# The linear attention's queries divided behind the product with the context, and the last bias added on GpSimd

**Trace summary.** How to read it: one execution, slowest core, us unless ns; L and a number is a source line. 1 busy time by engine, 2 the same in 40 slices (tenths; PEclk the granted TensorE clock), 3 DMA queues, 4 the chain that set the end, 5 groups by cost and what they waited for, 6 DMA issues and landing times.

```text
span 1089.5 us, 17478 instructions
## 1 busy us (share of the span) xinstructions
PE 1054.6 (97%) x6572; PEld 687.2 (63%) x6572; DVE 733.3 (67%) x1165; ACT 731.8 (67%) x864; POOL 666.1 (61%) x365
## 2 busy tenths in 40 slices
PE   8899999999999998999999999999999999989997
PEld 7665555555655553788886655555655555458986
DVE  4655576666666687976886466675756667687677
ACT  3257787777777788384255777787777777855434
POOL 2059888979788998100103888988879797911000
PEclk9999999999999999999999999999999999999999
DMA  5100210001101001201002120001000001020101
GB/s 169 40 30 20 69 30 31 20 30 33 42 34 31 30 21 59 88 1 49 20 1 88 49 68 30 30 21 30 30 30 20 30 26 34 20 82 6 40 1 39
DMA packets 29951, 41.52 MB, mean 38 GB/s; under 512 B 4102, under 2 KB 22956, under 8 KB 29868
## 3 DMA queue, kind: packets, MB, share of 16 engines
q1 hardware_dynamic: 29836, 40.39, 11.3%
q10 hardware_dynamic: 32, 0.01, 0.0%
HBM read 38.16 MB, written 2.23 MB: 37 GB/s over the span
## 4 chain that ended last, share of the span: by engine, by line
PE 85%; DVE 8%; ACT 3%; issue 2%; DMA 1%; POOL 0%; ACTq 0%; SPq 0%; DVEq 0%
PE ps L1476 19%; PE ps L1436 18%; PE ps L1455 15%; PE ps L1408 9%; PE ps L1489 9%; PE ps L1416 4%; PE ps L1600 4%; PE ps L1465 2%; DVE mpart L841 2%; DVE acc L983 1%; PE ps L1641 1%; PE ps L1387 1%; DVE rec L800 1%; ACT xT L1176 1%; ACT pb L1262 1%
## 5 line engine op out<-in xcount | busy, mean ns | idle before, releaser
L697 POOL TENSOR_TENSOR acc<-acc,pb 128x1024 f32<-128x1024 f32 x176 | 421.6, 2395 | 68.4 <-ACT pb L1262 52.2
L841 DVE TENSOR_REDUCE mpart<-ps 128x1 f32<-128x512 f32 x512 | 328.3, 684 | 188.8 <-PE ps L1436 187.7
L1262 ACT ACTIVATE pb<-ps 128x1024 f32<-128x1024 f32 x256 | 261.9, 1023 | 131.8 <-PE ps L1455 130.6
L1223 ACT COPY ps<-mb 128x1024 f32<-128x1024 f32 x256 | 260.3, 1017 | 28.0 <-DMA mb<-negative_rows 3.9
L1476 PE MATMUL ps<-pb,vn 128*64 128x512 f32 x1024 | 247.5, 605 | 0.6 <-ACT o_raw L1236 0.6
L1436 PE MATMUL ps<-pt 64*128 64x512 f32 x1536 | 234.7, 410 | 6.8 <-DVE mpart L841 5.4
L1436 PEld LDWEIGHTS ps<-pt 64*128 64x128 f32 x1536 | 135.7, 185 | 125.1 <-issue 95.1
L1455 PE MATMUL ps<-pt 64*128 64x512 f32 x1536 | 202.5, 393 | 8.5 <-ACT ps L1223 8.4
L1455 PEld LDWEIGHTS ps<-pt 64*128 64x128 f32 x1536 | 145.4, 185 | 51.9 <-ACT ps L1223 19.3
L549 POOL TENSOR_TENSOR rstd<-veps,nhalf 128x4 f32<-128x4 f32 x16 | 18.1, 1132 | 204.2 <-DVE veps L772 204.1
L1476 PEld LDWEIGHTS ps<-pb,vn 128*64 128x64 f32 x1024 | 62.4, 136 | 114.7 <-issue 76.7
(11 more groups left out here) (172 smaller groups left out, 1561.7 us busy)
## 6 DMA issues: line engine op xcount, KB each, us to landing
mb<-negative_rows SPq DMA_DIRECT2D x32, 512.0 KB, 3.7
wraw<-in_L_cond_W_qkv_dram SPq DMA_DIRECT2D x32, 128.0 KB, 2.4
wvraw<-in_L_cond_W_qkv_dram SPq DMA_DIRECT2D x16, 128.0 KB, 3.7
negative_rows<-negT SPq DMA_DIRECT2D x128, 1.0 KB
Wof<-in_L_cond_W_out_dram SPq DMA_DIRECT2D x2, 1024.0 KB, 6.0
W1s<-in_L_cond_W_dram SPq DMA_DIRECT2D x2, 1024.0 KB, 5.0
W2s<-in_L_cond_W_dram SPq DMA_DIRECT2D x2, 1024.0 KB, 7.6
xs<-in_x_dram SPq DMA_DIRECT2D x4, 256.0 KB, 5.6
```

The source lines that it names most:

```text
L697: g_.tensor_tensor(acc[:, c, :, :], other, pb[:, s % 4, :, :], ALU.add).then_inc(presum_done, 1)
L841: v.tensor_reduce(mpart[:, h * TPC + t, kc:kc + 1], ring[bank], AX.X, ALU.max).then_inc(ring_free[bank], 1)
L1223: a.copy(st[S % 2], mb[:, S // TT % NC, :, :]).then_inc(fill_done, 1)
L1262: a.activation(pb[:, s % 4, :, :], st[s % 2], ACT.Exp, scale=DH ** -0.5).then_inc(exp_done, 1)
```

**Timings so far.**

| what | value |
|---|---|
| time, median of three | 1090.7 us |
| profiled execution: its time, its span | 1091.48 us, 1089.5 us |
| PE busy | 1054.6 us (97%) |
| DVE, ACT, POOL busy | 733.3, 731.8, 666.1 us |
| TensorE's granted clock, mean | 0.997 of full speed |
| chain that ended last: PE, DVE, ACT | 85%, 8%, 3% |

**Task.**

```python
xn = layer_norm(x, norm_g, norm_b)
q = (xn @ Wq + bq).reshape(B, T, H, dh)      # B 2, T 1024, H 16, dh 16
k = (xn @ Wk + bk).reshape(B, T, H, dh)
v = (xn @ Wv + bv).reshape(B, T, H, dh)
q = jax.nn.softmax(q, axis=-1)
k = jax.nn.softmax(k, axis=1)
ctx = jnp.einsum('bnhd,bnhl->bhdl', k, v)
y = jnp.einsum('bnhd,bhdl->bnhl', q, ctx).reshape(B, T, D)
scale, shift = jnp.split(jax.nn.silu(emb) @ emb_W + emb_b, 2, axis=-1)
h = layer_norm(y, sn_g, sn_b) * (1.0 + scale) + shift
h = jax.nn.silu(h) @ out_W + out_b
return x + gate_msa * h
```

**Modification.** The queries stay undivided when they are turned. VectorE takes the product with the context out of PSUM and multiplies it by the reciprocal of the sums on the way to Y (`take_linear`), in place of ScalarE's copy; four banks hold the products instead of two. The queries of the first half are turned ahead of the context's product, those of the second half behind it. On VectorE both halves are taken and measured before the rows of either are scaled. The addition of the last bias goes from VectorE to GpSimd, where it stands behind the third normalisation. In the second batch the second half's xh is turned ahead of the first output product, into two other banks. The first sum of the queries stands behind all the additions of the bias. The declarations of the semaphores are left out.

```diff
@@ -338,7 +338,10 @@
 
         def lnT_ps(b, k, h, j):
 
-            return ps[:, (6 if (b, k, h) == (0, 0, 1) else 4) + j, :]
+            return ps[:, (6 if (b, k, h) in ((0, 0, 1), (B - 1, 3, 1)) else 4) + j, :]
+
+        def ya_ps(t):
+            return ps[:, (2, 3, 0, 1)[t % 4], 0:D]
 
         qv_ps = [ps[:, t if t < 4 else 4 + t % 2, :] for t in range(TT)]
 
@@ -710,6 +713,11 @@
                         split_w(b + 1, 1)
                     if k == 1:
                         layer_norm(b, 2)
+                pool.wait_ge(gbias_done, 3 * b + 3)
+                pool.wait_ge(xhat_done, (ln_seq(b, 2) + 1) * 2)
+                for n in range(4):
+                    g_.tensor_tensor(xs[:, 2 * n:2 * n + 2, :], xs[:, 2 * n:2 * n + 2, :],
+                                     gbias[:, :, :].to_broadcast([P, 2, D]), ALU.add).then_inc(bias_part, 1)
                 layer_norm(b, 3)
 
 
@@ -720,7 +728,7 @@
             for s, n in ((exp_done, EXP_CREDIT), (pv_done, PV_CREDIT), (st_full, ST_CREDIT),
                          (presum_done, PRESUM_CREDIT), (sum_full, SUM_CREDIT), (ring_free[0], 1), (ring_free[1], 1), (ring_free[2], 1), (ring_free[3], 1),
                          (ring_free[4], 1), (o_free, 1), (norm_done, 1), (resid_done, Y_CREDIT),
-                         (qv_done, 4), (ya_done, 2)):
+                         (qv_done, 4), (ya_done, 4)):
                 dve.sem_inc(s, n)
 
             def first_modulation():
@@ -878,14 +886,10 @@
                 dve.wait_ge(gelu_done, b * 16 + n + 1)
                 v.tensor_tensor(OTl[:, m, cs], OT[:, m, cs], OTh[:, m, cs].bitcast(F32), ALU.subtract).then_inc(gl_done, 1)
 
-            def add_bias(b, k, hs):
+            def add_bias(b, k):
 
                 dve.wait_ge(gbias_done, 3 * b + k + 1)
-                i = v.tensor_tensor(xs[:, hs, :], xs[:, hs, :], gbias[:, :, :].to_broadcast([P, hs.stop - hs.start, D]), ALU.add)
-                if k == 2:
-                    i.then_inc(bias_part, 1)
-                elif hs.stop == TT:
-                    i.then_inc(bias_done, 1)
+                v.tensor_tensor(xs[:, :, :], xs[:, :, :], gbias[:, :, :].to_broadcast([P, TT, D]), ALU.add).then_inc(bias_done, 1)
 
             def split_w1(b):
 
@@ -1051,7 +1055,7 @@
                     if n == 6:
                         split_w2(b)
                     if n == 10:
-                        add_bias(b, 1, slice(0, TT))
+                        add_bias(b, 1)
                     if n in BESIDE_W1:
                         beside(BESIDE_W1[n])
                     if n == LN1_AFTER:
@@ -1089,7 +1093,7 @@
                     q = heads_of(h)
                     dve.wait_ge(qv_done, b * 8 + 4 * h + 4 + 4)
                     v.tensor_reduce(qmx[:, h * 4:h * 4 + 4, :], q, AX.X, ALU.max).then_inc(q_step, 1)
-                    dve.wait_ge(q_step, b * 6 + 3 * h + 1)
+                    dve.wait_ge(q_step, b * 6 + h + 1)
                     v.tensor_tensor(q, q, of_head(qmx, h), ALU.subtract).then_inc(qsub_done, 1)
 
                 def over_sum(h, before):
@@ -1098,8 +1102,15 @@
                     v.tensor_reduce(qsum[:, h * 4:h * 4 + 4, :], q, AX.X, ALU.add).then_inc(q_step, 1)
                     dve.wait_ge(q_step, b * 6 + before + 1)
                     v.reciprocal(qrs[:, h * 4:h * 4 + 4, :], qsum[:, h * 4:h * 4 + 4, :]).then_inc(q_step, 1)
-                    dve.wait_ge(q_step, b * 6 + before + 2)
-                    v.tensor_tensor(q, q, of_head(qrs, h), ALU.mult).then_inc(q_done, 1)
+
+                def take_linear(t):
+
+
+                    dve.wait_ge(q_step, b * 6 + 4 + 2 * (t // 4))
+                    dve.wait_ge(ya_full, b * 8 + t + 1)
+                    v.tensor_tensor(Y[:, t, :].rearrange("p (h d) -> p h d", d=DH1),
+                                    ya_ps(t).rearrange("p (h d) -> p h d", d=DH1),
+                                    qrs[:, t, :].unsqueeze(2).to_broadcast([P, H1, DH1]), ALU.mult).then_inc(ya_done, 1)
 
                 beside(AFTER_W2[0])
                 for t in range(4):
@@ -1117,36 +1128,31 @@
                     v.tensor_tensor(ktmp[:, h:h + 1], kmx[:, h:h + 1], bkc[:, h:h + 1], ALU.add).then_inc(kb_step, 1)
                     dve.wait_ge(kb_step, n + 2)
                     v.tensor_tensor(knb[:, h:h + 1], bkc[:, h:h + 1], ktmp[:, h:h + 1], ALU.subtract).then_inc(kb_step, 1)
-                add_qv_bias(4)
-                add_qv_bias(5)
-                over_sum(0, 1)
-                add_qv_bias(6)
-                add_qv_bias(7)
+                for t in range(4, TT):
+                    add_qv_bias(t)
                 less_max(1)
+                over_sum(0, 2)
                 dve.wait_ge(ke_done, b * 2 + 2)
                 v.reciprocal(krs, ksum).then_inc(krs_done, 1)
                 dve.wait_ge(krs_done, b + 1)
                 for h in range(KD):
-                    if h == 1:
-                        add_bias(b, 2, slice(0, 2))
                     dve.wait_ge(ctx_full, b * 2 + h + 1)
                     v.scalar_tensor_tensor(cm[:, h, :], ps[:, h, 0:P], krs[:, h:h + 1], blockdiag[:, :],
                                            ALU.mult, ALU.mult).then_inc(ctx_done, 1)
                 over_sum(1, 4)
                 for h in range(2):
                     for t in range(4 * h, 4 * h + 4):
-                        dve.wait_ge(ya_done, b * 8 + t + 1 + 2)
+                        take_linear(t)
+                    for t in range(4 * h, 4 * h + 4):
+                        dve.wait_ge(ya_done, b * 8 + t + 1 + 4)
                         tile_statistics(Y, t)
                     statistics(b, 3, h)
+                for h in range(2):
                     scale_rows(b, 3, h, Y)
-                    if h == 0:
-                        add_bias(b, 2, slice(2, 4))
                 for t in range(TT):
                     if t % 2 == 0:
                         dve.wait_ge(bias_part, b * 4 + t // 2 + 1)
                     residual(b, 16, t)
-                    if t in (1, 2):
-                        add_bias(b, 2, slice(2 * t + 2, 2 * t + 4))
 
 
         @block.scalar
@@ -1338,17 +1344,17 @@
                         act.wait_ge(kn_full, b * 4 + h * 2 + c + 1)
                         a.copy(KN[:, c * 4:c * 4 + 4, h * P:(h + 1) * P],
                                ps[:, 2 * h + c, :].rearrange("p (t n) -> p t n", n=P)).then_inc(kn_done, 1)
-                query_exp(1)
-                for c in range(2):
+                def queries_turned(c):
                     for h in range(KD):
                         act.wait_ge(qt_full, b * 4 + c * 2 + h + 1)
                         a.copy(QT[:, h, c * CH:(c + 1) * CH], ps[:, 4 + h, :]).then_inc(qt_done, 1)
-                    if c == 0:
-                        a.activation(small[:, 18 + b:19 + b], ones[:, 0:1], ACT.Silu)
-                    beside(LATE_VALUES[c])
-                    for t in range(4 * c, 4 * c + 4):
-                        act.wait_ge(ya_full, b * 8 + t + 1)
-                        a.copy(Y[:, t, :], ps[:, 2 + t % 2, 0:D]).then_inc(ya_done, 1)
+
+                queries_turned(0)
+                query_exp(1)
+                queries_turned(1)
+                beside(LATE_VALUES[0])
+                a.activation(small[:, 18 + b:19 + b], ones[:, 0:1], ACT.Silu)
+                beside(LATE_VALUES[1])
                 layer_norm(b, 3, ACT.Silu, [0])
                 beside(LATE_VALUES[2])
                 layer_norm(b, 3, ACT.Silu, [1])
@@ -1379,7 +1385,10 @@
 
                 n = ln_seq(b, k) * 2 + h
                 pe.wait_ge(xhat_done, n + 1)
-                if n > 1:
+                if (b, k, h) == (B - 1, 3, 1):
+                    for bank in range(2):
+                        pe.wait_ge(ring_free[bank], RING[b, "end"][bank] + 1)
+                elif n > 1:
                     pe.wait_ge(lnT_done, 2 * n)
                 rows_of = xh_next if k == 0 else xh
                 for j in range(KD):
@@ -1643,6 +1652,8 @@
                     i.then_inc(qv_full, 1)
 
                 def queries_transposed(c):
+
+                    pe.wait_ge(qexp_done, b * 2 + c + 1)
                     for h in range(KD):
                         for t in range(4):
                             n = c * 4 + t
@@ -1676,33 +1687,33 @@
                             i = nc.tensor.transpose(ps[:, 2 * h + c, t * P:(t + 1) * P], KE[:, h, n * P:(n + 1) * P], ident[:, :])
                         i.then_inc(kn_full, 1)
                 pe.wait_ge(qv_done, b * 8 + 8 + 4)
+                queries_transposed(0)
                 for h in range(KD):
                     pe.wait_ge(kn_done, b * 4 + 2 * h + 2)
                     for t in range(TT):
                         i = mm(ps[:, h, 0:P], KN[:, t, h * P:(h + 1) * P], QV[:, t, D + h * P:D + (h + 1) * P],
                                start=(t == 0), stop=(t == TT - 1))
                     i.then_inc(ctx_full, 1)
+                pe.wait_ge(qt_done, b * 4 + 2)
+                queries_transposed(1)
```

(17 more changed lines are left out.)

**Predicted.** In the linear attention's tail, the time each half's rows are ready was taken to bound the kernel. Losses of 2 us (second batch) and about 3 us (first) summed to about 5 us slower: 1096.0 us, 1092.5 to 1101.0.

**After the run.** The changed kernel takes 1097.42 us, the median of six runs (1095.32 to 1100.77), beside 1090.68 us for the kernel before (six runs, 1089.23 to 1090.96). The times of one kernel spread over several microseconds here, so kernels are compared by ratios, and stretches of the traces (the profiled executions) are measured from a mark inside each trace. The profiled execution took 1098.37 us, with a span of 1096.4 us.

A forecast was written before the change was run, and what follows sets the result against it.

The forecast's parts named there:

- VectorE becomes the only worker of the tail, and the first half's rows come late: Linear attention's tail, second batch: first half's rows ready near 1078.6 us instead of 1075.6, second's near 1080.0 instead of 1080.7.
- The delay costs 2 us in the second batch and 3 in the first: Tails: second batch's output products end near 1088.7 us instead of 1086.7; first batch's delay of about 3 us passes through.
- If the clock fell, the products would cost a few microseconds more: TensorE would idle some 6 us before the scaled rows; at 1.2 GHz the products would cost a few us more.
- The bias on GpSimd leaves little on the path: The last bias's addition, moved to GpSimd, was said to leave little on the path; no size was given.
- The table load and the copies held up the old tail: Faster (0.08): if they held up both halves and VectorE's takes overlap better, 1.5 us a batch saved, 1087.7 us.

**Why the prediction was right, and where its sum was not.**

The forecast was 1096.0 us, between 1092.5 and 1101.0, slower; the time is 1097.42 us. The main cause lies in the tail of the linear attention (from the first turning of a batch's exponentiated keys, their transposition on TensorE, to the start of its last residual addition): the tails of the two batches became 4.93 and 2.65 us longer. The loss has two parts, and both come from work put in a row on VectorE. VectorE takes and measures both halves of the product before it scales either, so the output products start late; and TensorE, left idle meanwhile, loses half its granted clock (0.50 of full speed where it was 1.00). Four kernels with the division behind the product and the bias on GpSimd separate the two. Spare turns are transpositions of the identity that TensorE does in its idle stretch and that nothing reads; where the first half is scaled early, it is scaled ahead of the second half's statistics, and in the second batch TensorE again turns the second half behind the third output product. The ratio to before:

| | TensorE left idle | TensorE given spare turns |
|---|---|---|
| both halves first (the change) | 1.0068 | 1.0041 |
| first half scaled early | 1.0036 | 1.0009 |

Spare turns are worth 0.27% in both rows (2.9 us of 1090), the order 0.32% in both columns (3.5 us). Each ratio carries about 0.15% of uncertainty either way, and a difference of two about 0.2% (2.4 us), so the split is approximate. The tails of the same four profiled executions give 5.0 and 4.5 us for the spare turns, 3.1 and 2.6 us for the order; which part is the larger stays open. That both must be undone is shown by the kernel with both, at 1.0009 with an interval of 0.9994 to 1.0025: its two tails add up to 51.71 us, as before.

- *VectorE becomes the only worker of the tail, and the first half's rows come late.* Right. Measured from the first turning of the keys, in the second batch, the first half is scaled 1.8 us later than before (16.22 against 14.39 us) and the second 1.7 us sooner; the prediction said 3.0 later and 0.7 sooner. Its prices were a little high at each step: the takes cost 1.35 and 1.42 us for four, not 1.5, and aggregation with the variance held VectorE for about 0.5 us, not 0.6.
- *The delay costs 2 us in the second batch and 3 in the first.* Mis-sized, too high. With the clock held at full speed and the order kept, the tails are 0.45 and 2.15 us longer than before, 2.6 us in all instead of 5. In the second batch of that kernel the eight output products start 18.84 us behind the first turning, where the prediction had 19.95, and take 7.07 us, where it had 7.44. This rests on the tails of one execution of each kernel; by the ratios that kernel is 0.41% (4.5 us) slower than before, with 1.0 us of the bias in it, and its interval of 1.0024 to 1.0058 does not settle the size.
- *If the clock fell, the products would cost a few microseconds more.* Named, but left out of the sum, and that was the step that failed: the clock did fall, in both tails. In the profiled execution it took 5.0 us of the tails (31.14 - 28.36 and 28.15 - 25.95), by medians 2.9 us. The trace of the kernel before had the warning: in its tails the longest wait of TensorE was 1.30 us, and the change makes waits of 3.85 and 5.36. The Trainium skill, TensorE: Matmul & The Clock Gate, Part 1: The HAM clock gate, says "the default state is throttled, and activity releases the throttle"; the trace agrees, with 0.50 granted after the wait and 1.00 again after some microseconds of work.
- *The bias on GpSimd leaves little on the path.* Nearly right. While GpSimd adds, VectorE's subtractions that read two tensors in SBUF take longer: the two xTl of the second batch took 1.01 and 1.36 us instead of 0.69 each. The turning of the keys comes 1.0 us later over both batches. Moving the bias alone between two otherwise equal kernels changed nothing measurable (1.0008 and 1.0009), though alone in the kernel before it gave 1.0030; that difference is unexplained.
- *The table load and the copies held up the old tail* (the way in which it would have been faster). They did leave the path, but in their place stand two times four takes on VectorE, 2.77 us; with VectorE's order turned back, the bias on VectorE and TensorE given spare turns, the kernel is level with before (1.0008), not faster.

So the direction came from the right mechanism, but that the time was so near the forecast was luck, because misses offset: by the tails the delay was put about 2.4 us too high, the clock was left out, and the bias was put at next to nothing.

**What to carry to other kernels.**

Moving work from ScalarE to a VectorE that already has the next steps of the same chain can take away the overlap between the two, even when less work is done in total, as here (VectorE 2.3 us and ScalarE 5.9 us less busy, the kernel 0.7% slower). When a change turns many short waits of TensorE into one long one, put the granted clock into the sum: the instructions behind the wait can run slower too. Before a reordering is judged, look for which engine will stand idle and what the first half could already have released.

**What the runs showed of the hardware.**

The clock does not need a long full stop to fall. With the first half's rows scaled early and no spare turns, it was at 0.50 in the first batch after a wait of 1.92 us, ahead of which TensorE had been busy for ten microseconds without a pause; in the tails of the kernel before, where the longest wait was 1.30 us, it stayed at 1.00. Timeline of TensorE behind that wait, where eight turnings take 1.93 us instead of 1.04:

```profile
571.02 1.93 PE L1398 MATMUL ps<-ident,xh 128*128 128x128 f32 x8 [1.92 <-DVE xh L789]
```

It also fell where TensorE worked in pieces at the start of the second batch's softmax attention, in the changed kernel but not in the kernel before, whose instructions there are the same. Windows of the changed kernel, in the columns of the windows above:

```profile
588.00:589.00 1.00, 0.64 (x6) 0.19 (x2) 0.48 (x2) 0.22 (x1) 0.64 (x1) 1.00 0.98 262
589.00:590.00 1.00, 0.52 (x3) 0.53 (x5) 0.93 (x2) 0.00 (x0) 1.00 (x1) 0.77 0.85 279
590.00:591.00 1.00, 1.00 (x6) 0.37 (x2) 0.00 (x0) 0.00 (x0) 0.72 (x1) 0.50 1.02 396
```

PE was busy for 0.64 us of the microsecond ahead of the fall and for 0.52 of the one in which it came. Such falls come and go between traces of kernels alike there: this one stands in four of the seven, and another, near 427 us, in three. So a profile of one execution can hold microseconds that the median does not.

GpSimd's additions slowed some of VectorE's instructions and not others. Timeline of the second batch after, GpSimd and then VectorE, and VectorE in the kernel before:

```profile
1050.47 5.50 POOL L719 TENSOR_TENSOR xs<-xs,gbias 128x512 f32<-128x512 f32 x4 [1.26 <-DVE xh L789]
```

```profile
1050.25 2.47 DVE L1083 TENSOR_TENSOR QV<-ps,qvbias 128x512 f32<-128x512 f32 x4
1053.83 1.01 DVE L926 TENSOR_TENSOR xTl<-xT,xTh 128x512 fp32r<-128x512 f32 x1 [1.11 <-ACT xT L1182]
1055.16 1.36 DVE L926 TENSOR_TENSOR xTl<-xT,xTh 128x512 fp32r<-128x512 f32 x1 [0.33 <-ACT xT L1182]
```

```profile
1046.65 2.48 DVE L1079 TENSOR_TENSOR QV<-ps,qvbias 128x512 f32<-128x512 f32 x4
1050.23 0.69 DVE L922 TENSOR_TENSOR xTl<-xT,xTh 128x512 fp32r<-128x512 f32 x1 [1.11 <-ACT xT L1176]
1051.58 0.69 DVE L922 TENSOR_TENSOR xTl<-xT,xTh 128x512 fp32r<-128x512 f32 x1 [0.65 <-ACT xT L1176]
```

QV, with one input in PSUM, took 2.47 us for four as before (2.48); xTl, with both in SBUF, took 0.69 before. The Trainium skill, SBUF — State Buffer, Who interferes with whom, states that a VectorE instruction with two SBUF inputs contends with a GpSimd instruction that reads SBUF, and that one with at most one SBUF input, outside VectorE's 2-port modes, does not contend with GpSimd. The trace agrees, with 1.01 and 1.36 us for xTl and 2.47 us for QV beside the additions of 5.50 us.
